# Attention block: row sums from ones columns in the product with V, division from PSUM on VectorE

**Profiler page.** One profiled execution on the slowest core, in us unless ns is written; L12 is line 12 of the kernel. 1 busy time (PEld: TensorE's weight loads), 2 busy tenths in 40 slices (PEclk: granted clock), 3 DMA queues, 4 the chain that ended last, 5 costly groups with the idle time before them and its releaser, 6 DMA issues.

```text
span 4933.1 us, 71880 instructions
## 1 busy us (share of the span) xinstructions
PE 4491.9 (91%) x23360; PEld 3135.7 (64%) x23360; DVE 3499.3 (71%) x3640; ACT 2694.9 (55%) x2961; POOL 3250.4 (66%) x1366
## 2 busy tenths in 40 slices
PE   6899999999998998999989999899999999899996
PEld 4666666666666666666666666666666666666674
DVE  6876868667686776767767677676766868677663
ACT  3565555555555555555555555555555555555553
POOL 2676766766667676676766767676676766766664
PEclk8999999999999999999999999999999999999998
DMA  3111121121211212111111211212111121111111
GB/s 125 58 44 61 52 72 59 53 67 46 75 58 49 70 56 69 54 59 65 54 63 56 68 54 57 70 56 72 50 61 61 52 72 59 52 67 55 51 52 71
DMA packets 153567, 301.54 MB, mean 61 GB/s; under 512 B 48592, under 2 KB 58064, under 8 KB 153168
## 3 DMA queue, kind: packets, MB, share of 16 engines
q1 hardware_dynamic: 153168, 296.49, 17.9%
HBM read 253.37 MB, written 42.47 MB: 60 GB/s over the span
## 4 chain that ended last, share of the span: by engine, by line
PE 61%; issue 14%; POOL 10%; DVE 10%; ACT 3%; SPq 1%; DMA 1%; DVEq 0%; POOLq 0%; ACTq 0%
PE ps_f L475 20%; PE ps_s L577 16%; PE ps_o L605 15%; POOL p_lo L1096 6%; PE ps_f L553 4%; PE ps_x L590 3%; DVE total L865 3%; DVE x_max L838 2%; POOL a_lo L1115 2%; SPq L324 1%; POOL h_lo L1101 1%; ACT prob L712 1%; ACT p_hi L719 1%; DVE gdev L936 1%; PE ps_f L538 1%
## 5 line engine op out<-in xcount | busy, mean ns | idle before, releaser
L1096 POOL TENSOR_TENSOR p_lo<-prob,p_hi 128x1024 fp32r<-128x1024 f32 x1024 | 2702.8, 2642 | 1442.2 <-ACT p_hi L719 1431.6
L712 ACT ACTIVATE prob<-ps_s 128x1024 f32<-128x1024 f32 x1024 | 1050.9, 1026 | 2006.2 <-PE ps_s L577 1949.3
L838 DVE TENSOR_REDUCE x_max<-ps_x 128x2 f32<-128x1024 f32 x1024 | 1253.7, 1224 | 1235.6 <-PE ps_x L590 1229.9
L475 PE MATMUL ps_f<-h_hi,w_ring 128*128 128x512 f32 x3024 | 1171.6, 428 | 44.9 <-DVE V L878 30.3
L865 DVE TENSOR_TENSOR total<-total,prob 128x1024 f32<-128x1024 f32 x768 | 1175.4, 1530 | 21.8 <-ACT prob L712 21.1
L719 ACT CAST p_hi<-prob 128x1024 fp32r<-128x1024 f32 x1024 | 1076.1, 1051 | 37.6
L577 PE MATMUL ps_s<-QK 64*128 64x512 f32 x6144 | 1021.7, 438 | 51.5 <-issue 46.2
L605 PE MATMUL ps_o<-p_hi,V 128*128 128x512 f32 x2048 | 856.0, 418 | 212.9 <-POOL p_lo L1096 203.6
L605 PE MATMUL ps_o<-p_lo,V 128*128 128x512 f32 x2048 | 831.1, 406 | 0.0
L577 PEld LDWEIGHTS ps_s<-QK 64*128 64x128 f32 x6144 | 515.4, 191 | 483.9 <-issue 424.9
L475 PEld LDWEIGHTS ps_f<-h_hi,w_ring 128*128 128x128 f32 x3024 | 584.4, 193 | 328.3 <-issue 185.5
(11 more groups left out here) (110 smaller groups left out, 3306.7 us busy)
## 6 DMA issues: line engine op xcount, KB each, us to landing
w_ring<-w_scr SPq DMA_DIRECT2D x251, 512.0 KB, 3.5
x_t<-x SPq DMA_DIRECT2D x64, 512.0 KB, 4.6
R<-r_scr SPq DMA_DIRECT2D x256, 128.0 KB, 2.9
res<-x SPq DMA_DIRECT2D x120, 256.0 KB, 3.0
out<-res SPq DMA_DIRECT2D x120, 256.0 KB, 2.2
m_row<-m_T SPq DMA_DIRECT2D x1024, 0.5 KB, 1.7
x<-x SPq DMA_DIRECT2D x17, 512.0 KB, 4.4
U<-x SPq DMA_DIRECT2D x16, 512.0 KB, 3.2
```

The source lines that it names most:

```text
L475: last = nc.tensor.matmul(bank, w(wh, k), mov[:, k, cols], start=(k == 0 and j == 0), stop=(k == KT - 1 and j == 2))
L712: nc.scalar.activation(prob[:, t], ps_s[:], ACT.Exp).then_inc(exp_done, 1)
L838: nc.vector.tensor_reduce(x_max[:, :, tile, th], ps_x[:], AX, ALU.max).then_inc(xmax_done, 1)
L1096: nc.gpsimd.tensor_tensor(p_lo[:, i % 2], prob[:, i % ST], p_hi[:, i % 2].bitcast(fp32), ALU.subtract).then_inc(p_lo_done, 1)
```

**Starting point.**

- median of 3 runs: 4929.41 us
- the profiled execution's own time: 4934.88 us
- its span, mean granted TensorE clock: 4933.1 us, 0.952
- TensorE busy (matmul): 4491.9 us, 91%
- VectorE busy: 3499.3 us, 71%
- ScalarE busy: 2694.9 us, 55%
- GpSimd busy: 3250.4 us, 66%
- chain that ended last, by engine: PE 61%, issue 14%, POOL 10%, DVE 10%, ACT 3%
- VectorE's adds of prob (L865): 1175.4 us in 768 of the form total + prob, 222.6 us in 128 of the form prob + prob
- TensorE at L605 idle until GpSimd's p_lo: 203.6 us, 110 times
- TensorE at L475 idle until VectorE's V: 58.8 us, 30 times
- TensorE at L538 idle until VectorE's QK: 36.3 us, 15 times
- TensorE at L605 idle until VectorE's U: 9.1 us, 15 times

**Reference program.**

```python
h = _group_norm(x, norm_w, norm_b)
qkv = jnp.einsum('nchw,oc->nohw', h, qkv_w) + qkv_b[None, :, None, None]
q, k, v = jnp.split(qkv, 3, axis=1)          # each to (N, 8, 64, 1024)
attn = jnp.einsum('nhds,nhdt->nhst', q, k) * scale
attn = jax.nn.softmax(attn, axis=-1)
out = jnp.einsum('nhst,nhdt->nhds', attn, v)
out = jnp.einsum('nchw,oc->nohw', out.reshape(N, Cc, H, W), proj_w) + proj_b[None, :, None, None]
return out + x
```

**Modification.** V becomes two stationary tiles per head and key tile: the high columns beside 64 ones columns, and the low columns beside 64 zero columns. The product with V takes three matmuls instead of two (high with p_hi, low with p_hi, high with p_lo), all into the same ps_o. One half of its partitions then holds the whole product, the other half the row sum of prob, once per partition. VectorE takes the reciprocal of the sums from PSUM and multiplies the product with it, from PSUM into U. The adds of prob, the ones matmuls, the transpose of the reciprocals, their way through DRAM, ScalarE's copies of ps_o, the adds of the two products and GpSimd's multiply are gone. The ring of prob tiles is 4 instead of 8, and V's high and low parts are written with one instruction per head.

```diff
-RING = ST
+RING = 4
-        V = sb("V", [P128, 2, ST, 2, 2 * D], f32r)
+        V = sb("V", [P128, 2, ST, 2, 2, 2 * D], f32r)
+        def v_part(par, piece, hd, which):
+            return V[:, par, piece * ST // 2:(piece + 1) * ST // 2, hd, which, hd * D:(hd + 1) * D]
...
                     if t == 0 and not at_start(H):
-                        pe.wait_ge(o_add_done, 2 * H - 1 + hd)
-                    for j, p in enumerate((p_hi, p_lo)):
-                        last = nc.tensor.matmul(ps_o[:, hd, :], V[:, par, t, hd, :], p[:, i % 2, hd, :],
-                                                start=(t == 0 and j == 0), stop=(t == ST - 1 and j == 1))
+                        pe.wait_ge(o_done, 2 * H - 1 + hd)
+                    for j, (which, p) in enumerate(((0, p_hi), (1, p_hi), (0, p_lo))):
+                        last = nc.tensor.matmul(ps_o[:, hd, :], V[:, par, t, hd, which, :], p[:, i % 2, hd, :],
+                                                start=(t == 0 and j == 0), stop=(t == ST - 1 and j == 2))
...
-                if not at_start(H):
-                    act.wait_ge(p_lo_done, g - ST + 1)
-                    act.wait_ge(sum_done, 7 * H - 7 + max(t, 1))
-                nc.scalar.activation(prob[:, t], ps_s[:], ACT.Exp).then_inc(exp_done, 1)
+                if not (isinstance(g, int) and g < RING):
+                    act.wait_ge(p_lo_done, g - RING + 1)
+                nc.scalar.activation(prob[:, i % RING], ps_s[:], ACT.Exp).then_inc(exp_done, 1)
...
-            def o_copy(H):
-            def add_unit(P, i):
-            def o_add(H, p, hs):
-            def recip(H, bank, maxima):
-            def r_copy(H, bank):
-            def totals(H, hs, bank):
-            def transpose_r(H, bank):
-            def spread_r(H, hs):
-            def divide_half(H, p, hs):
...
+            def normalise(H, p, hs):
+                dve.wait_ge(pv_done, (H + 1) * ST)
+                for hd in range(2):
+                    own, sums = slice(hd * D, (hd + 1) * D), slice((1 - hd) * D, (2 - hd) * D)
+                    nc.vector.reciprocal(R[own, :], ps_o[sums, hd, :]).then_inc(rcp_done, 1)
+                    dve.wait_ge(rcp_done, 2 * H + 1 + hd)
+                    nc.vector.tensor_tensor(U[own, p, half_cols(hs)], ps_o[own, hd, :], R[own, :], ALU.mult).then_inc(o_done, 1)
...
-                        o_add(H - 1, p_, hs_)
+                        normalise(H - 1, p_, hs_)
...
-                act.wait_ge(mul_done, 2 * P + 2)
+                act.wait_ge(o_done, 4 * P + 4)
                 nc.scalar.copy(a_hi[:, p, :], U[:, p, :]).then_inc(a_hi_done, 1)
...
+            for hd in range(2):
+                for par in range(2):
+                    others = slice((1 - hd) * D, (2 - hd) * D)
+                    nc.gpsimd.memset(V[:, par, :, hd, 0, others].bitcast(fp32), 1.0)
+                    last = nc.gpsimd.memset(V[:, par, :, hd, 1, others].bitcast(fp32), 0.0)
```

More of the change, by code:

```diff
@@ L102, in build @@
     w_scr = nc.dram_tensor("w_scr", [3 * PAIRS + KT, P128, 2 * KT * P128], fp32, kind="Internal").ap()
-    r_scr = nc.dram_tensor("r_scr", [2, 2, HALF], fp32, kind="Internal").ap()
     with ExitStack() as ctx:
@@ L126, in build @@
         v32 = sb("v32", [P128, HALF])
-        total = sb("total", [P128, 2, 2, HALF])
-        o_tmp = sb("o_tmp", [P128, HALF])
         res = sb("res", [P128, RES, HALF])
@@ L140, in build @@
         n_max = sb("n_max", [P128, ST])
-        rcp = sb("rcp", [P128, ST])
-        rT = sb("rT", [ST, P128])
         bn6 = sb("bn6", [P128, KT, 2, 6])
@@ L168, in build @@
         mtrans_done = sem("mtrans_done")
-        total_done = sem("total_done")
-        rtrans_done = sem("rtrans_done")
         gavg_done = sem("gavg_done")
@@ L177, in build @@
         v_hi_done = sem("v_hi_done")
-        o_copy_done = sem("o_copy_done")
         a_hi_done = sem("a_hi_done")
@@ L185, in build @@
         mcopy_done = sem("mcopy_done")
-        sum_done = sem("sum_done")
         kq_lo_done = sem("kq_lo_done")
         v_lo_done = sem("v_lo_done")
-        o_add_done = sem("o_add_done")
         rcp_done = sem("rcp_done")
-        rcopy_done = sem("rcopy_done")
+        o_done = sem("o_done")
         stat_done = sem("stat_done")
@@ L202, in build @@
         p_lo_done = sem("p_lo_done")
-        mul_done = sem("mul_done")
         a_lo_done = sem("a_lo_done")
@@ L206, in build @@
         pick_set = sem("pick_set")
+        v_const_set = sem("v_const_set")
         const_in = sem("const_in")
@@ L213, in build @@
         m_in = sem("m_in")
-        r_out = sem("r_out")
-        r_in = sem("r_in")
         res_in = [sem(f"res_in{i}") for i in range(RES)]
@@ L247, in last_res @@
         def last_res(m):
-            return (x_t[:, 0, :], x_t[:, 1, :], prob[:, 0].rearrange("p h s -> p (h s)"), x_3[:])[m]
+            return (x_t[:, 0, :], x_t[:, 1, :], res[:].rearrange("p a s -> p (a s)"), x_3[:])[m]
         def last_w(m, wh, k):
@@ L397, in body @@
                         load_w(3 * PAIRS + m + 1, 1, False)
[L398 to L401, removed]
                     if i == 11 and two_ahead:
@@ L440, in _ @@
             sp.wait_ge(h_lo_done, KT * N_IMG)
-            sp.wait_ge(p_lo_done, PAIRS * N_IMG * UNITS - 4)
-            sp.wait_ge(sum_done, 7 * (2 * PAIRS * N_IMG - 1) + 1)
+            sp.wait_ge(res_out[0], LAST * (16 * PROJ // RES))
+            sp.wait_ge(res_out[1], LAST * (16 * PROJ // RES))
             for m in range(KT):
                 sp.dma_start(last_res(m), x[LAST, m * P128:(m + 1) * P128, :]).then_inc(last_res_in[m], 16)
-            spread_r(2 * PAIRS * N_IMG - 1, 1)
-            sp.wait_ge(res_out[0], LAST * (16 * PROJ // RES))
-            sp.wait_ge(res_out[1], LAST * (16 * PROJ // RES))
             for c in range(PROJ):
@@ L626, in _ @@
             pe.wait_ge(pick_set, 3)
+            pe.wait_ge(v_const_set, 1)
             scores(0, 0, 0)
@@ L652, in body @@
                             claim(small)
-                            if has_prev or q > ST:
-                                totals(H - 1, 1 - i // ST, small)
                             if i < ST or pair_ahead:
                                 transpose_max(H + 1, small)
-                        if i % ST == 6 and (has_prev or q > ST):
-                            transpose_r(H - 1, small)
                         kind, part = (chunk_at(q - 1, has_prev, has_next) if q > 0 else ("kq", 1, 0)), 1
@@ L676, in _ @@
             last_half = 2 * PAIRS * N_IMG - 1
-            bank_free[0], bank_free[1] = [(rcp_done, last_half)], [(rcopy_done, last_half)]
+            bank_free[0], bank_free[1] = [], []
             pe.wait_ge(a_hi_done, last_pair)
@@ L686, in _ @@
                 if c == 4:
[L687 to L694, removed]
+                    pe.wait_ge(o_done, 2 * last_half + 2)
                 for k in range(KT - 1):
@@ L706, in exp_unit @@
                 g = P * UNITS + i
-                H, t = 2 * P + i // ST, i % ST
                 act.wait_ge(scores_done, g + 1)
-                if not at_start(H):
-                    act.wait_ge(p_lo_done, g - ST + 1)
-                    act.wait_ge(sum_done, 7 * H - 7 + max(t, 1))
-                nc.scalar.activation(prob[:, t], ps_s[:], ACT.Exp).then_inc(exp_done, 1)
+                if not (isinstance(g, int) and g < RING):
+                    act.wait_ge(p_lo_done, g - RING + 1)
+                nc.scalar.activation(prob[:, i % RING], ps_s[:], ACT.Exp).then_inc(exp_done, 1)
             def p_hi_unit(P, i):
@@ L718, in p_hi_unit @@
                     act.wait_ge(pv_done, g - 1)
-                nc.scalar.copy(p_hi[:, i % 2], prob[:, i % ST]).then_inc(p_hi_done, 1)
+                nc.scalar.copy(p_hi[:, i % 2], prob[:, i % RING]).then_inc(p_hi_done, 1)
             def kq_hi(P, j, idx, bank):
@@ L738, in v_hi @@
                 act.wait_ge(vtrans_done, P * 2 + piece + 1)
-                dst = V[:, par, piece * ST // 2:(piece + 1) * ST // 2].rearrange("p t h c -> p (t h) c")[:, :, 0:D]
-                nc.scalar.copy(dst, ps_f[:, bank, :].rearrange("p (a c) -> p a c", c=D)).then_inc(v_hi_done, 1)
-            def o_copy(H):
-                act.wait_ge(pv_done, (H + 1) * ST)
-                nc.scalar.copy(o_tmp[0:D, :], ps_o[D:P128, 0, :]).then_inc(o_copy_done, 1)
-                nc.scalar.copy(o_tmp[D:P128, :], ps_o[0:D, 1, :]).then_inc(o_copy_done, 1)
+                src = ps_f[:, bank, :].rearrange("p (t h c) -> p t h c", h=2, c=D)
+                for hd in range(2):
+                    last = nc.scalar.copy(v_part(par, piece, hd, 0), src[:, :, hd, :])
+                last.then_inc(v_hi_done, 1)
             def a_hi_pair(P, p):
-                act.wait_ge(mul_done, 2 * P + 2)
+                act.wait_ge(o_done, 4 * P + 4)
                 nc.scalar.copy(a_hi[:, p, :], U[:, p, :]).then_inc(a_hi_done, 1)
@@ L796, in body @@
                     H = 2 * P + i // ST
-                    if i % ST == 0 and (has_prev or q > 0):
```

(46 more changed lines are left out.)

**Effect.** The edit cost 14.5% of the run time.

The changed kernel takes 5646.01 us (5645.41 to 5648.89) against 4927.15 us before in the same comparison: 1.1452 times as long, 95% interval 1.1414 to 1.149, or 719 us more. The profiled execution's span is 5643.7 us at a mean granted clock of 0.925 (before: 0.952).

What follows compares the result with a forecast made beforehand. TensorE was taken to bound the kernel outside a few waits. From 4929 us, +30 for matmuls added, work removed and shorter waits, and +590 for pauses at the division gave 5550, less hidden GpSimd work 5520 us, range 5270 to 5820.

Steps and rivals of the forecast that it cites:

- the mechanism: At tile 0 of the next half, TensorE's product with V waits until VectorE's two reciprocals and two multiplies leave ps_o.
- 43 ns over a plain operation on 8 elements: VectorE's reciprocal: 199 ns for 8 elements, read as some 6.3 ns an element against about 1, so 3.3 us for 512.
- The rival: Reciprocal's 43 ns are fixed; it streams in about 0.7 us, 2.9 us chain fits, about 4880 us; chance of faster 0.08.
- chain 8.2 us: VectorE at each half's boundary: two reciprocals and two multiplies in a row, 2 x (3.3 + 0.69 + 0.1) us.
- 3.6 us of other work: TensorE's work beneath VectorE's chain: 2.9 us of other work and 0.7 us of the first head's matmuls.
- 4.6 us of standing: TensorE stands about 4.6 us before the product with V, 128 times: +590 us.
- The 30 us taken off: Pauses will hide some GpSimd work at image starts, so the forecast goes from 5550 to 5520 us.
- the pauses may lower the granted clock: TensorE's granted clock, 0.952 over the run before, may fall; no size given, left to the range.
- +30 us for everything but the pause: Sum without the division: +465 for added matmuls, about -275 for work removed from TensorE, -160 for shorter waits.
- 465: TensorE's added work: two more 128x512 matmuls take 0.455 us, times 1024 units, +465 us.
- 275 + 160: Savings: about 275 us from totals and small transposes removed from TensorE, 160 us from its shorter waits.
- The three waits: TensorE's waits on VectorE and on GpSimd's p_lo, about 280 us, of which the prediction counted -160 us.

**Why the prediction was right.**

The prediction was 5520 us, range 5270 to 5820, slower with 0.88. The time is 5646 us: the direction and the mechanism held, and the centre is 126 us low, by two errors that partly cancel.

**The main cause.** At the boundary of every half, TensorE stands before the product with V until VectorE has run reciprocal, multiply, reciprocal, multiply out of the PSUM tile that the product will overwrite. With the reciprocal replaced by a copy of the same 64x512 tile (which leaves the division out) and nothing else changed, the kernel took 4799 us: 847 us less, and 2.7% less than the kernel before. The loss is the reciprocal's, run while that tile is held.

**The reciprocal's size, from 8 elements.** The prediction took 43 ns over a plain operation on 8 elements (worked out from one on 4), put all of it down to the elements, made it 6.3 ns an element and 3.3 us for 512. Measured: 3355 ns. That all of the 43 ns goes by the element was a choice that the rows before couldn't settle, since the two operations also differ in kind; to hit within 2% from it was partly luck. The rival, a fixed cost with a 0.7 us stream, falls. (By the prediction's own sum the rival's time would be 4929 + 30, some 4960 us, and not 4880.) The Trainium skill, "VectorE: DVE Perf Modes", section "Walkthrough: the 8-slice pipeline in each mode", says that the reciprocal repeats its divide step 8 times; it gives no duration. This case's rows agree that it is slow by the element: 1743 ns for 256 against 3341 ns for 512 is 6.24 ns for each further element. The instance of 8 elements, 199 ns, lies on the same line: less 6.24 ns an element, all three leave 146 to 149 ns.

**The pause.** Forecast: chain 8.2 us, 3.6 us of other work under it, 4.6 us of standing, 128 times, 590 us. Measured: in the chain of waits from 2408.51 to 2416.70, 8.2 us; waits for U 575 us, in 127 boundaries. The term was right to 3%. The 30 us taken off because the pauses would hide GpSimd's work came true as well: TensorE waited 129 us for p_lo, against 159 with the copy in the reciprocal's place.

**The clock behind the pause was left out of the sum, and it is worth 200 us or more.** The prediction said that the pauses may lower the granted clock and left that to the range. At the boundary read here the granted clock is 1.00 up to the end of a 3.15 us pause and 0.56 in the 3.8 us behind it, where the second head's three matmuls, the scores and the maxima product take 1.35 + 2.00 + 0.43 us. With the second head's pause filled with unused matmuls, at 97 of the 127 boundaries, the same three pieces took 0.92 + 1.12 + 0.23 us, 1.5 us less; the mean granted clock rose from 0.925 to 0.969, and the kernel fell from 5646 to 5486 us while computing more. That the clock does this is therefore shown. The 160 us are 1.65 us a filled boundary, and by estimate 210 us for all 127. The Trainium skill, "TensorE: Matmul & The Clock Gate", section "Part 1: The HAM clock gate", describes a clock that is halved unless TensorE is active; the trace agrees, with matmuls at about half speed right behind a pause of 3 us.

The standing (568 us more than with the copy) and this (210), less the 30 us for p_lo, make some 750 of the 847 us. The rest was not isolated, but most of it can be the clock too: in the changed kernel TensorE had matmuls under way for 706 us of the time at the lower level, with the copy for 115. Half of the difference, 295 us, is an estimate of what the clock cost over the whole run.

**The rest of the change was mis-sized the other way.** The sum gave +30 us for everything but the pause; with the cheap copy in place it measures -129 us. Two terms were off. First, the third matmul costs 349 us (4799 with it, 4450 without) and not 465. Its matmuls added 417 us of busy time to TensorE, but TensorE's idle time fell by 68: where it waits anyway, part of the matmul is hidden. Second, all that was removed was worth more: 4450 is 477 us under the kernel before, where the sum counted 275 + 160. The waits of TensorE on V and QK (59 + 36 us) vanished, p_lo fell from 204 to 159 us, and with fewer small pauses the granted clock rose from 0.952 to 0.986, which the sum did not count at all. How the 477 us divide among these was not isolated, and 4450 is one execution. (The three waits that the prediction added up to about 280 us make 299 in the table.)

**What would have made the change pay.** Freeing the PSUM tile first (four copies of 64x512, 0.69 us each) and dividing later took away the wait for U, but with two 64x512 reciprocals in the next two units the kernel still took 5171 us, because VectorE then freed other PSUM banks late (345 us of waits on V and QK). With four pieces of 64x256 late in the half it took 5191 us: they made VectorE late for the next read-out. With one 128x512 reciprocal for both heads in unit 4 it took 4809 us, 2.5% faster than the kernel before. How much of that last step is the halved time and how much the place was not told apart.

**What to carry to other kernels.**

When a change moves a division onto full tiles, price the reciprocal by the elements of a partition and look for even a tiny instance of it in the trace; then ask which tile is held while it runs. Read a PSUM accumulator out with plain copies first, and lay the partitions so that one reciprocal serves all 128. When a new pause recurs on TensorE, count beside the pause the half-speed matmuls behind it: here about 1.65 us for two pauses of together 4.5.

**What the runs showed of the hardware.**

- The reciprocal's time goes by the elements of a partition and not by the partitions: 64x512 took 3341 ns and 128x512 took 3330 ns from SBUF, 64x512 from PSUM 3355 ns, 64x256 from SBUF 1743 ns. A copy of 64x512 from PSUM took 689 ns.
- More than 1300 useless matmuls made the kernel 160 us faster, by holding the granted clock (0.925 to 0.969).
- A multiply of two SBUF tiles of 64x256 took between 0.42 and 2.34 us in one run (mean 860 ns), and the trace ties the difference to GpSimd: the 194 of the 512 multiplies during which GpSimd ran nothing all took 416 to 424 ns, the other 318 took 1.13 us in the mean. The reciprocal of the same shape, with one SBUF input, kept to 1.73 to 1.75 us, and the copies out of PSUM to 0.68 to 0.69 us, with GpSimd at work or not. In the other direction GpSimd's subtraction p_lo fell from 2642 to 2397 ns in the changed kernel, where the adds of prob are gone. No run changed GpSimd's work alone.
